# An attention and FFN block on eight cores: softmax tiles transposed by VectorE and DMA instead of TensorE, and the last FFN tile in four pieces

### Which function is being tuned?

```python
# x: (8, 2048, 1024), one sequence for each core
B, S, D = src.shape
H, bs = (HEAD, BLOCK)                 # 8 heads, blocks of 64 rows
dk = D // H
nb = S // bs
q = (src @ Wq + bq).reshape(B, nb, bs, H, dk)
k = (src @ Wk + bk).reshape(B, nb, bs, H, dk)
v = (src @ Wv + bv).reshape(B, nb, bs, H, dk)
scores = jnp.einsum('bnqhd,bnkhd->bhnqk', q, k) * dk ** (-0.5)
probs = jax.nn.softmax(scores, axis=-1)
out = jnp.einsum('bhnqk,bnkhd->bnqhd', probs, v).reshape(B, S, D)
return out @ Wo + bo
...
b_weight = jnp.sign(weight)
return jnp.einsum('bsi,oi->bso', x, b_weight)
...
x = _layernorm(x + attn(x))
x = _layernorm(x + ffn(x))
```

### What was edited?

No P is transposed by TensorE any more. VectorE transposes those of tiles 0 and 1, each in eight instructions on 32 by 32 blocks of all heads, into buffers that are set to zero at the start; a DMA transposes those of tiles 2 and 3, on the queue that also transposes x and the FFN weight. Around this the order of work changes: the scores of tiles 0 and 1 come one and two chunks earlier, the exponentials and softmax steps move up, ScalarE takes the exponential of tile 2 ahead of the eviction of tile 0's attention output, and half of tile 1's V projection moves ahead of the attention output of tile 0. At the end, the last tile's FFN runs in four pieces of 256 columns; ScalarE normalizes tile 13 as well as tile 14; VectorE subtracts the last tile's mean while ScalarE computes its reciprocal deviation, then VectorE scales 640 columns in two parts and ScalarE 384, and the three parts are stored separately.

```diff
--- before.py
+++ after.py
...
 Y_BEHIND = F_BEHIND + 1
-P_ON_PE = 4
+P_ON_DVE = 2
 SP_STORE = 12
 LAST = NT - 1
-LAST_PIECES = ((0, 512), (512, 768), (768, 1024))
+LAST_PIECES = ((0, 256), (256, 512), (512, 768), (768, 1024))
+ON_ACT = (NT - 3, NT - 2)
+SCALED_DVE = ((0, 320), (320, 640))
+SCALED_ACT = (640, 1024)
 LATE_CENTER = 3
...
     u += [("Q1", i) for i in range(2, 8)]
-    u += [("QK", n) for n in range(8, 18)] + [("S", 0)] + [("QK", n) for n in range(18, 21)] + [("S", 1)]
-    u += [("QK", n) for n in range(21, 24)]
-    u += [("P", 0), ("V", 0), ("V", 1), ("P", 1), ("S", S_AHEAD)]
+    u += [("QK", n) for n in range(8, 17)] + [("S", 0), ("QK", 17), ("QK", 18), ("S", 1)]
+    u += [("QK", n) for n in range(19, 24)]
+    u += [("V", 0), ("V", 1), ("S", S_AHEAD), ("V", 2)]
     for t in range(NT):
         first, rest = slot_chunks(t)
         u += [("A", 2 * t), ("A", 2 * t + 1)]
+        if 0 < t and t + V_AHEAD < NT:
+            u += [("V", 2 * (t + V_AHEAD))]
         if t + V_AHEAD < NT:
-            u += [("V", 2 * (t + V_AHEAD)), ("V", 2 * (t + V_AHEAD) + 1)]
-        if 0 < t and t + 1 < P_ON_PE:
-            u += [("P", t + 1)]
+            u += [("V", 2 * (t + V_AHEAD) + 1)]
         u += [("QK", n) for n in first]
...

-            return d_pT[t % 2], 16 * (t // 2 - 1)
+            return d_pT[t % 2], 16 * (t // 2)

...

-            def v(t):
+            def v(t, halves):
                 g, j = divmod(t, GT)
                 if t == 0:
                     e.wait_ge(d_wv, 16)
-                for hf in range(2):
+                for hf in halves:
                     bank = take("V", 2 * t + hf)
...

-            def p_transpose(t):
-                if t == 0:
-                    e.wait_ge(dve_idb, 1)
-                e.wait_ge(dve_pn, t + 1)
-                bank = take("P", t)[:, :].bitcast(BF16)
-                for h in range(H):
-                    mm = e.transpose(bank[:, h * 128:(h + 1) * 128],
-                                     pn[t % 2][:, h * 128:(h + 1) * 128], ident_bf[:, :])
-                mm.then_inc(pe_p, 1)
-
             def attn_out(t):
                 e.wait_ge(act_v, 2 * t + 2)
-                if t < P_ON_PE:
+                if t < P_ON_DVE:
                     e.wait_ge(dve_p, t + 1)
...
                 q1(u)
-            for n in range(8, 18):
+            for n in range(8, 17):
                 qk(n)
             scores(0)
-            for n in range(18, 21):
+            qk(17)
+            qk(18)
+            scores(1)
+            for n in range(19, 24):
                 qk(n)
-            scores(1)
-            for n in range(21, 24):
-                qk(n)
-            p_transpose(0)
-            v(0)
-            p_transpose(1)
+            v(0, (0, 1))
             scores(S_AHEAD)
+            v(1, (0,))
             for t in range(NT):
                 first, rest = slot_chunks(t)
                 attn_out(t)
                 if t + V_AHEAD < NT:
-                    v(t + V_AHEAD)
-                if 0 < t and t + 1 < P_ON_PE:
-                    p_transpose(t + 1)
+                    v(t + V_AHEAD, (0, 1) if t > 0 else (1,))
                 for n in first:
...
             def normalize_on_act(t):
+                i = t - ON_ACT[0]
                 e.wait_ge(act_rstd, t + 1)
-                e.activation(shift[:, :], nmz[:, t:t + 1], AF.Identity,
+                e.activation(shift[:, i:i + 1], nmz[:, t:t + 1], AF.Identity,
                              scale=rstd[:, t:t + 1]).then_inc(act_shift, 1)
-                e.wait_ge(act_shift, 1)
+                e.wait_ge(act_shift, i + 1)
                 e.activation(row[t % NR][:, :], row[t % NR][:, :], AF.Identity,
-                             bias=shift[:, :], scale=rstd[:, t:t + 1]).then_inc(act_y, 1)
+                             bias=shift[:, i:i + 1], scale=rstd[:, t:t + 1]).then_inc(act_y, 1)

...
                 e.activation(rstd[:, LAST:NT], lnv[:, LAST:NT], AF.Exp, scale=-0.5).then_inc(act_rstd, 1)
+
+            def scale_last():
+                t = LAST
+                e.wait_ge(act_rstd, t + 1)
+                e.wait_ge(dve_zc, 1)
+                off = slice(*SCALED_ACT)
+                e.activation(row[t % NR][:, off], row[t % NR][:, off], AF.Identity,
+                             scale=rstd[:, t:t + 1]).then_inc(act_y, 1)
+                e.wait_ge(act_y, len(ON_ACT) + 1)
+                e.dma_start(y_h[t * 128:(t + 1) * 128, off], row[t % NR][:, off]).then_inc(d_yl, 16)
+                e.wait_ge(d_yl, 16)

...
             q1_evict(6)
-            for n in range(8, 18, 2):
+            for n in range(8, 17, 2):
                 qk_evict(n)
+            exp(0)
             qk_evict(18)
-            exp(0)
+            exp(1)
             qk_evict(20)
             qk_evict(22)
-            exp(1)
             v_evict(0)
             for t in range(NT):
                 first, rest = slot_chunks(t)
-                ao_evict(t)
                 if t == 0:
                     exp(S_AHEAD)
+                ao_evict(t)
                 if 0 < t <= LATE_CENTER:
...
                 z_stats(t)
-            normalize_on_act(LAST - 1)
+                if t in ON_ACT:
+                    normalize_on_act(t)
             z_stats_last()
+            scale_last()

...
                 e.memset(pn[1][:, :], 0.0).then_inc(dve_set, 1)
+                for i in range(P_ON_DVE):
+                    e.memset(pT[i][:, :], 0.0).then_inc(dve_set, 1)

...

-            def p_evict(t):
-                e.wait_ge(pe_p, t + 1)
-                if t >= 2:
-                    e.wait_ge(pe_a, 2 * (t - 1))
-                e.tensor_copy(pT[t % 2][:, :], bank_of("P", t)[:, :].bitcast(BF16)).then_inc(dve_p, 1)
+            def p_transpose(t):
+                e.wait_ge(dve_pn, t + 1)
+                if t == 0:
+                    e.wait_ge(dve_set, 2 + P_ON_DVE)
+                for b in range(2):
+                    for i in range(2):
+                        for j in range(2):
+                            src, dst = b * BL + 32 * i, b * BL + 32 * j
+                            op = e.transpose(
+                                pT[t % 2][dst:dst + 32, :].rearrange("p (h q) -> p h q", h=H)[:, :, src:src + 32],
+                                pn[t % 2][src:src + 32, :].rearrange("p (h k) -> p h k", h=H)[:, :, dst:dst + 32])
+                op.then_inc(dve_p, 1)

...
                     e.wait_ge(dve_set, 2)
-                elif t < 2 + P_ON_PE:
-                    e.wait_ge(pe_p, t - 1)
+                elif t < 2 + P_ON_DVE:
+                    e.wait_ge(dve_p, t - 1)
                 else:
...
                     e.wait_ge(dve_z, 2 * t + i + 1)
-                    if i == 0:
-                        for p in range(2):
-                            e.bn_stats(bst[:, p * 6:(p + 1) * 6],
-                                       row[t % NR][:, p * 256:(p + 1) * 256]).then_inc(dve_bst, 1)
-                    else:
-                        e.bn_stats(bst[:, (i + 1) * 6:(i + 2) * 6], row[t % NR][:, off]).then_inc(dve_bst, 1)
+                    e.bn_stats(bst[:, i * 6:(i + 1) * 6], row[t % NR][:, off]).then_inc(dve_bst, 1)
                 e.wait_ge(dve_bst, 4)
                 e.bn_aggr(bmv[:, :], bst[:, :]).then_inc(dve_bmv, 1)

             def normalize_last():
                 t = LAST
+                e.wait_ge(dve_bmv, 1)
+                for lo, hi in (SCALED_ACT, (0, SCALED_ACT[0])):
+                    e.tensor_scalar(row[t % NR][:, lo:hi], row[t % NR][:, lo:hi], bmv[:, 0:1], None,
+                                    op0=ALU.subtract).then_inc(dve_zc, 1)
                 e.wait_ge(act_rstd, t + 1)
-                e.wait_ge(dve_bmv, 1)
-                for hf in range(2):
-                    off = slice(hf * 512, (hf + 1) * 512)
-                    e.tensor_scalar(row[t % NR][:, off], row[t % NR][:, off], bmv[:, 0:1], rstd[:, t:t + 1],
-                                    op0=ALU.subtract, op1=ALU.mult).then_inc(dve_y, 1)
+                e.wait_ge(dve_zc, 2)
+                for lo, hi in SCALED_DVE:
+                    e.tensor_scalar(row[t % NR][:, lo:hi], row[t % NR][:, lo:hi], rstd[:, t:t + 1], None,
+                                    op0=ALU.mult).then_inc(dve_y, 1)

...
             q1_evict(7)
-            for n in range(9, 18, 2):
+            for n in range(9, 16, 2):
                 qk_evict(n)
             softmax_in(0)
-            qk_evict(19)
+            qk_evict(17)
             softmax_sum(0)
             softmax_out(0)
             softmax_in(1)
+            qk_evict(19)
+            p_transpose(0)
+            softmax_sum(1)
+            softmax_out(1)
             qk_evict(21)
             qk_evict(23)
-            softmax_sum(1)
-            softmax_out(1)
-            p_evict(0)
-            p_evict(1)
+            p_transpose(1)
             softmax_in(S_AHEAD)
             for t in range(NT):
                 ao_evict(t)
-                if 0 < t and t + 1 < P_ON_PE:
```

(39 more changed lines are left out.)

### Where does the old version spend its time?

How to read it: one execution, slowest core, us unless ns; L and a number is a source line. 1 busy time by engine, 2 the same in 40 slices (tenths; PEclk the granted TensorE clock), 3 DMA queues, 4 the chain that set the end, 5 groups by cost and what they waited for, 6 DMA issues and landing times.

```text
span 322.5 us, 5755 instructions; the slowest of 8 cores (319.4 to 322.5 us)
## 1 busy us (share of the span) xinstructions
PE 305.9 (95%) x1842; PEld 153.8 (48%) x1842; DVE 159.1 (49%) x354; ACT 153.8 (48%) x292; POOL 69.4 (22%) x76
## 2 busy tenths in 40 slices
PE   5859999999999999999999999999999999998991
PEld 3525884444555444444444444444444444444441
DVE  2602422156477572451726572351725678664565
ACT  0303321132698845446444735446444764674453
POOL 4911329930000010101001402121111331320000
PEclk9989999999999999999999999999999999999997
DMA  7999999999999587832345433340332684433224
GB/s 197 191 192 272 168 168 170 168 169 170 146 112 221 101 131 144 157 73 55 110 68 130 112 118 66 129 69 15 115 67 85 113 188 140 130 65 100 87 80 195
DMA packets 58013, 41.81 MB, mean 130 GB/s; under 512 B 47464, under 2 KB 47488, under 8 KB 57984
## 3 DMA queue, kind: packets, MB, share of 16 engines
q0 software_dynamic: 10176, 25.69, 37.8%
q1 hardware_dynamic: 47808, 15.75, 26.4%
HBM read 34.09 MB, written 8.39 MB: 132 GB/s over the span
## 4 chain that ended last, share of the span: by engine, by line
PE 90%; DMA 6%; DVE 1%; issue 1%; POOL 1%; ACT 1%; DVEq 0%; ACTq 0%; SPq 0%; POOLq 0%
PE pb L326 26%; PE pb L395 18%; PE pb L356 17%; PE pb L419 16%; DMA wq_sb<-wq 5%; PE pb L309 4%; PE pb L281 2%; PE pb L381 2%; PE pb L344 2%; DMA row<-x 1%; POOL wq_sb L1009 1%; PE pb L367 1%; PE pb L257 1%; PE pb L406 1%; PE pb L291 1%
## 5 line engine op out<-in xcount | busy, mean ns | idle before, releaser
L395 PE MATMUL pb<-wo_sb,ao 128*128 128x512 bf16 x256 | 58.0, 379 | 1.3 <-ACT ao L534 1.3
L356 PE MATMUL pb<-wv_sb,xfm 128*128 128x512 bf16 x256 | 57.9, 379 | 0.0
L326 PE MATMUL pb<-xfm,wk_sb 128*128 128x512 bf16 x256 | 56.7, 379 | 0.0
L419 PE MATMUL pb<-swt_sb,cT 128*128 128x512 bf16 x240 | 53.9, 379 | 0.0
L1001 POOL TENSOR_TENSOR row<-row,bo_bc 128x1024 f32<-128x1024 f32 x16 | 37.3, 2348 | 50.4 <-DVE pn L750 44.3
L326 PEld LDWEIGHTS pb<-xfm,wk_sb 128*128 128x128 bf16 x256 | 24.8, 98 | 29.6
L395 PEld LDWEIGHTS pb<-wo_sb,ao 128*128 128x128 bf16 x256 | 23.9, 97 | 28.9 <-issue 1.4
L356 PEld LDWEIGHTS pb<-wv_sb,xfm 128*128 128x128 bf16 x256 | 24.4, 98 | 26.4
L419 PEld LDWEIGHTS pb<-swt_sb,cT 128*128 128x128 bf16 x240 | 23.5, 98 | 28.3
L501 ACT ACTIVATE k_fm<-pb,bcol 128x512 bf16<-128x512 f32 x24 | 16.5, 687 | 40.4 <-PE pb L326 40.4
L552 ACT ACTIVATE r1c<-row,nm 128x1024 bf16<-128x1024 f32 x16 | 18.4, 1150 | 33.3 <-DVE nm L769 33.3
(11 more groups left out here) (81 smaller groups left out, 301.6 us busy)
## 6 DMA issues: line engine op xcount, KB each, us to landing
row<-x POOLq DMA_DIRECT2D x12, 512.0 KB, 5.4
y<-row POOLq DMA_DIRECT2D x12, 512.0 KB, 3.2
row<-x SPq DMA_DIRECT2D x4, 512.0 KB, 6.2
wq_sb<-wq POOLq DMA_DIRECT2D x8, 256.0 KB, 12.5
wk_sb<-wk POOLq DMA_DIRECT2D x1, 2048.0 KB, 33.9
wv_sb<-wv POOLq DMA_DIRECT2D x1, 2048.0 KB, 48.7
wo_sb<-wo POOLq DMA_DIRECT2D x1, 2048.0 KB, 60.6
stg<-x POOLq DMA_DIRECT2D x8, 256.0 KB, 33.8
```

Source lines behind the costliest of these rows:

```text
L326: mm = e.matmul(bank[:, :], wt[:, k * D + m * 128: k * D + (m + 1) * 128], xfm[g % 2][:, k * 512:(k + 1) * 512], start=(k == 0), stop=(k = ...
L356: mm = e.matmul(bank[:, :], xfm[g % 2][:, k * 512 + j * 128: k * 512 + (j + 1) * 128], wv[:, k * D + hf * 512: k * D + (hf + 1) * 512], st ...
L395: mm = e.matmul(bank[:, :], ao[t % 2][:, k * 128:(k + 1) * 128], wo[:, k * D + hf * 512: k * D + (hf + 1) * 512], start=(k == 0), stop=(k ...
L419: mm = e.matmul(bank[:, :], cT[t % NCT][:, k * 128:(k + 1) * 128], swt[:, k * D + hf * 512: k * D + (hf + 1) * 512], start=(k == 0), stop= ...
```

### How long did it take before?

| | |
|---|---|
| time, median of 3 runs | 324.63 us (324.13 to 324.7) |
| time of the profiled execution | 324.03 us |
| its span (slowest core, first to last instruction) | 322.5 us |
| spans of the eight cores | 319.4 to 322.5 us |
| mean granted TensorE clock, by core | 0.987 to 0.997 |
| TensorE matmul busy | 305.9 us, 95% of the span |
| VectorE busy | 159.1 us, 49% |
| ScalarE busy | 153.8 us, 48% |
| GpSimd busy | 69.4 us, 22% |
| chain that ended last | TensorE 90%, DMA 6%, VectorE 1%, ScalarE 1% |

### Faster or slower?

New time over old: 1.0042, so close to no change.

The changed kernel is slower: 324.82 us (median of 20 runs) against 323.74 us for the kernel before, measured again beside it (20 runs). The ratio is 1.0042, with a 95% interval of 1.0026 to 1.0058, so about 1.4 us (0.8 to 1.9) lost where 1.6 us were forecast as gained. The ratio compares runs in the fast state of the chip alone (one run of the kernel before, at 372.62 us, was in a slow one), so it is not quite the quotient of the two medians.

A forecast was written before the change was run, and what follows sets the result against it. From 82 us on it took TensorE's run of matmuls as the bound; gains of 1.1 us (two P transposes), 0.1 us (first projection) and 0.4 us (tail) made 1.6 us off 324.63: 323.0 us, 8 in 10 between 321.6 and 324.6.

The forecast's parts named there:

- The sum, term by term: Whole kernel: gains of 1.1, 0.1 and 0.4 us add to 1.6 us off 324.63, giving 323.0 us.
- 0.1 us at the first projection: First output projection: TensorE begins it at about 86.1 us instead of 86.18, a gain of 0.1 us.
- TensorE runs one matmul after another, so what is taken out comes off the end: From 82 us on: a TensorE instruction removed there should shorten the kernel; before that TensorE runs against VectorE's softmax.
- the DMA transposes look early enough, tile 3 with under 2 us in hand: DMA transposes of P, tiles 2 and 3: in time for TensorE, with about 5 us and under 2 us spare.
- The two transposes give 1.1 us: Tiles 2 and 3: each P transpose holds TensorE for 0.55 us; removing both gains 1.1 us.
- 0.43 us for a VectorE transpose of 256 columns: VectorE's 16 small transposes ahead of tile 2's softmax: estimated at 0.43 us each, 6.9 us in all.
- The walk through VectorE's queue: Before the first output projection: tile 2's scores at 84.1 us, exp until 84.8, eviction until 86.0, projection about 86.1.
- TensorE idle 1.4 us: Before the first output projection: TensorE stands idle 1.4 us; at 0.35 us a VectorE transpose this would go too.
- The tail gives 0.4 us: Kernel end: without tile 13's normalize on VectorE the aggregate starts at about 317.3 instead of 317.69 us; 0.4 us gained.
- The strongest way to a slower time: VectorE's transposes take 0.6 us: First output projection: at 0.6 us each it starts some 2.7 us later, kernel ends about 325.7 us; slower given 0.14.

### Why was the prediction wrong?

**The main cause.** The change made the kernel 1.4 us slower because TensorE, relieved of four small transposes, then waited for two other engines. Two P transposes of 0.45 us each were traded for two places on SyncE's queue of DMA transposes, which was already full from 81 to 105 us before the change; TensorE waited 1.1 us for the P of tile 3 on the slowest core. And ScalarE's eviction of tile 0's attention output was put behind an exponential that waits for VectorE, where 7.1 us of transposes now stand; TensorE waited 1.5 us for it before the first output projection. With P of tiles 2 and 3 back on TensorE and ScalarE's eviction ahead of that exponential, neither wait was left, and the kernel took 0.9974 of the time before (0.9955 to 0.9994), with VectorE's 7.1 us of transposes still in it. With only the eviction moved it took 1.0047, with only the two P transposes back 1.0025.

**The sum, term by term.** The prediction added up gains of 1.1 us for the two P transposes of tiles 2 and 3, 0.1 us at the first projection and 0.4 us at the end. On the slowest cores of the two traces the first became a loss of 0.4 us: 0.9 us saved, and 1.3 us lost to the wait for P of tile 3 with the drain around it (from the output projection of tile 2 to the attention output of tile 3 it was 4.75 us instead of 3.46). The second became a loss of 0.6 us, the third a gain of 0.3 us. In all 0.7 us are lost, the difference of the two profiled spans. The measured 1.4 us (0.8 to 1.9) is more. Over its 20 runs the mean span of a core is 321.4 us, against 320.6 us in 30 runs of the kernel before that were taken beside the experiments: 0.8 us, about as in the sum. For the slowest of the eight cores, which sets the time, the mean spans are 323.4 and 322.3 us, 1.1 us apart. The clock has little part in the mean: over all cores and runs it was granted at 0.9931 and 0.9937, by estimate 0.2 us of 320. Why the slowest core loses more than the mean stays open.

**The step: TensorE runs one matmul after another, so what is taken out comes off the end.** This failed first. It was true of the slowest core before. In the changed kernel another chain was longer: from 85 to 107 us the chain that ended last ran along SyncE's queue. A TensorE that is early there only waits more. With the eviction moved alone, the wait before the projection vanished, the wait for P of tile 3 grew from 1.1 to about 3 us, and the time stayed at 1.0047 of before.

**The step: the DMA transposes look early enough, tile 3 with under 2 us in hand.** Wrong, and this is where the 1.1 us went: the time in the queue was put at nothing. Before, P of tile 3 was written at 100.75 us, a DMA transpose of P landed 3.2 us after its issue (median), and TensorE took up tile 3 at 106.19 us, or 0.9 us sooner without the two transposes; that leaves 1.3 us by estimate, if the issue can start at once. In the changed kernel it could not. P was written at 100.72 us, issued at 103.21 us behind a weight transpose and the first centred tile, and landed 3.74 us later. One issue follows another on this queue, and ahead of it the issues of three x tiles took 3.6 to 4.6 us each, where the same instruction takes 1.2 us later on. Putting P of tile 3 two places earlier took its wait away and gave 1.0011 of before (0.9979 to 1.0042), but the weights of the FFN then came late on six of eight cores, and in the traces (means of eight cores) 1.25 us were gained up to tile 3 and 1.06 us lost again behind it. With the eviction moved as well, 0.7 to 1.7 us of waiting for P and 0.2 to 1.0 us for weights were left, at 0.999 of before. Taking the two P transposes off the queue removed both waits. That the amount of work on the queue, and not its order, is the limit is argued from these runs and not shown: no order but these two was tried.

**The two transposes give 1.1 us.** The turn of tile 1 fell from 8.28 to 7.83 us, so 0.45 us each, slightly under the 0.55 us. A small error.

**0.43 us for a VectorE transpose of 256 columns.** Right: eight took 3.57 us, 0.446 each. The walk through VectorE's queue was still 0.7 us too short: the projection began at 86.80 us, not 86.1. Of this 0.3 us are the transposes (16 of them), the rest small gaps. The prediction saw TensorE idle 1.4 us there (it was 1.5), but called it a missed gain instead of asking why ScalarE's eviction must stand behind the exponential. With the eviction moved, the projection began 1.2 us sooner than before, counted from the first K projection (36.4 instead of 37.5 us, mean of eight cores); the prediction had put what could be gained there at 1.5 us (84.7 instead of 86.18). The Trainium skill, "VectorE: DVE Perf Modes", section "The three transpose paths", lists a 128 by 128 transpose at 390 ns on TensorE, 311 ns on VectorE and 1309 ns by DMA. A P has eight such blocks, and the trace does not agree: TensorE took 0.61 us for all eight (and VectorE 0.69 us for the copy), VectorE 3.57 us for the filled half of the blocks, and the DMA 3.74 us to landing for tile 3, 3.3 us in the median of its 14 transposes of P.

**The tail gives 0.4 us.** Right in kind, a little large. The last aggregate came 0.38 us earlier, counted from the start of the last FFN, and the span ended 0.28 us earlier (10.56 to 10.28 us, mean of eight cores): subtracting the mean on its own made the scaling start 1.37 instead of 1.18 us after the aggregate. The tail alone on the kernel before measured 1.0007 (0.9975 to 1.004), too coarse to show it.

**The strongest way to a slower time: VectorE's transposes take 0.6 us.** The time it named, 325.7 us, was near the mark, but by luck: they took 0.446 us. The case that came, a full DMA queue, was not among those weighed.

**Open.** Why some issues on this queue take 2 to 5 us between about 78 and 100 us, and 1.2 us later, was not tried. Which entry it is changes with the order: the third x tile took 3.6 us in the changed kernel and 1.3 us with P of tiles 2 and 3 back on TensorE, where a weight behind it took 4.1 us. Loads of x and weights run beside it for a part of that stretch.

### What carries over to other kernels?

Before moving work from the busiest engine to a DMA queue, lay out that queue's own timeline in the stretch: each issue in order, with its duration there and not its median over the span, and ask for everything behind the new entry when it is needed. Where two chains run side by side into the same engine, mending one can show little until the other is mended too, so try them together before calling either harmless. And when an engine's queue gets longer, see which eviction stands behind its result in another engine's order; one swap there was worth 0.5% once the queue was relieved.

### What was not expected of the hardware?

A wait of two to three microseconds can cost TensorE more than its length. Behind waits of 2.0, 2.1, 2.6 and 3.3 us, 16 matmuls took 5.30 us instead of 3.62 us, with a granted clock of 0.66 to 0.69 over the stretch, so 1.7 us on top of the wait. It did not happen each time: behind a wait of 2.1 us on core 0 of the changed kernel the 16 matmuls took 3.61 us, and of the eight cores that waited 2.6 to 3.5 us when ScalarE's eviction alone was moved, four ran on at full clock, the one with the longest wait among them.
